# The masked seam, a two-step change of the sort's layout, 512-wide evictions and an early first sort step in an adaLN block with grouped routing

**Profiler page.** One profiled execution on the slowest core, in us unless ns is written; L12 is line 12 of the kernel. 1 busy time (PEld: TensorE's weight loads), 2 busy tenths in 40 slices (PEclk: granted clock), 3 DMA queues, 4 the chain that ended last, 5 costly groups with the idle time before them and its releaser, 6 DMA issues.

```text
span 460.9 us, 5148 instructions
## 1 busy us (share of the span) xinstructions
PE 419.8 (91%) x1636; PEld 279.7 (61%) x1636; DVE 402.1 (87%) x785; ACT 260.2 (56%) x398; POOL 260.0 (56%) x123
## 2 busy tenths in 40 slices
PE   2889998999869999999999999988569999999995
PEld 2564457546647777777777777766326565565553
DVE  5996686489989999999999999999999689997772
ACT  4218753233867787788778877775534334442420
POOL 0000218300027998899888988885647765776652
PEclk9989999999959999999999999999969999999998
DMA  8733000000059444444445777400059996991003
GB/s 251 300 111 112 1 0 2 0 1 0 1 142 242 164 183 183 184 183 182 183 182 228 274 266 263 156 0 1 1 186 318 313 313 240 344 333 52 0 1 91
DMA packets 26221, 69.01 MB, mean 150 GB/s; under 512 B 2769, under 2 KB 11601, under 8 KB 25426
## 3 DMA queue, kind: packets, MB, share of 16 engines
q1 hardware_dynamic: 21696, 66.56, 40.4%
q10 hardware_dynamic: 4498, 2.12, 1.6%
HBM read 37.21 MB, written 29.36 MB: 144 GB/s over the span
## 4 chain that ended last, share of the span: by engine, by line
DVE 52%; PE 36%; issue 7%; POOL 2%; ACT 1%; DMA 1%; SPq 0%; DVEq 0%; ACTq 0%; POOLq 0%
PE keys_ps L1703 10%; DVE keys_ps L1159 6%; DVE keys L1163 5%; DVE keys_ps L1160 5%; DVE keys L1162 5%; PE keys_ps L1551 4%; PE keys_ps L1697 3%; DVE keys_ps L1141 3%; PE keys_ps L1699 3%; PE keys_ps L1698 3%; DVE keys L1142 2%; PE keys_ps L1417 2%; POOL hid_lo L592 2%; DVE xn L898 2%; PE wide_ps L1527 2%
## 5 line engine op out<-in xcount | busy, mean ns | idle before, releaser
L576 POOL TENSOR_TENSOR held<-silu,gate 128x1024 f32<-128x1024 f32 x56 | 134.5, 2407 | 31.5 <-ACT gate L784 27.2
L592 POOL TENSOR_TENSOR hid_lo<-hid,hid_hi 128x1024 fp32r<-128x1024 f32 x31 | 73.7, 2383 | 42.0 <-ACT hid_hi L832 42.0
L781 ACT ACTIVATE silu<-wide_ps,cols_sb 128x1024 f32<-128x1024 f32 x64 | 71.6, 1119 | 32.7 <-PE wide_ps L1636 32.7
L784 ACT ACTIVATE gate<-wide_ps,cols_sb 128x1024 f32<-128x1024 f32 x64 | 71.6, 1118 | 17.1 <-PE wide_ps L1636 17.1
L832 ACT ACTIVATE hid_hi<-hid 128x1024 fp32r<-128x1024 f32 x31 | 32.8, 1058 | 71.4 <-DVE hid L1329 67.4
L1703 PE MATMUL keys_ps<-hid,wdown_sb 128*128 128x512 f32 x132 | 64.3, 613 | 7.5 <-DVE hid L1329 7.5
L1329 DVE TENSOR_TENSOR hid<-back,wide_ps 128x1024 f32<-128x1024 f32 x49 | 57.9, 1214 | 9.9 <-issue 7.3
L1634 PE MATMUL wide_ps<-h2hi,wup_hi 128*128 128x512 f32 x128 | 57.2, 447 | 2.1 <-ACT probt L744 2.1
L1634 PE MATMUL wide_ps<-h2hi,wgate_hi 128*128 128x512 f32 x128 | 51.3, 401 | 0.0
L1636 PE MATMUL wide_ps<-h2lo,wup_hi 128*128 128x512 f32 x128 | 51.0, 399 | 0.0
L1635 PE MATMUL wide_ps<-h2hi,wup_lo 128*128 128x512 f32 x128 | 50.9, 398 | 0.0
(11 more groups left out here) (258 smaller groups left out, 839.4 us busy)
## 6 DMA issues: line engine op xcount, KB each, us to landing
spill<-held SPq DMA_DIRECT2D x52, 512.0 KB, 2.6
back<-spill SPq DMA_DIRECT2D x52, 512.0 KB, 4.5
x_sb<-in_x SPq DMA_DIRECT2D x8, 256.0 KB, 5.1
tabi_sb<-in_tabi SPq DMA_DIRECT2D x1, 2048.0 KB, 11.0
gated<-probt SPq DMA_DIRECT2D x4, 512.0 KB, 7.5
out_y<-res ACTq DMA_DIRECT2D x16, 128.0 KB, 2.0
w_raw<-in_wup SPq DMA_DIRECT2D x1, 1024.0 KB, 4.7
w_raw<-in_wgate SPq DMA_DIRECT2D x1, 1024.0 KB, 6.9
```

What stands on the lines that cost most here:

```text
L576: nc.gpsimd.tensor_tensor(product_at(q).rearrange("p s c -> p (s c)"), silu[:, q % 2], gate[:, q % 2], ALU.mult).then_inc(pair_made, 1)
L592: nc.gpsimd.tensor_tensor(hid_lo[:, j % 2], hid[:, q % RING], hid_hi[:, j % 2].bitcast(F32), ALU.subtract).then_inc(low_made, 1)
L781: nc.scalar.activation(silu[:, q % 2], wide_ps[0][:, :], ACT.Silu, bias=cols_sb[:, V_UP + k:V_UP + k + 1]).then_inc(silu_ready, 1)
L784: nc.scalar.activation(gate[:, q % 2], wide_ps[1][:, :], ACT.Identity, bias=cols_sb[:, V_GATE + k:V_GATE + k + 1]).then_inc(gate_kept, 1)
```

**Starting point.**

| | us |
|---|---|
| median of 3 runs | 462.08 |
| the profiled execution, its own time | 462.67 |
| its span from first to last instruction | 460.9 |
| mean granted TensorE clock, share of full speed | 0.972 |
| busy in the span: TensorE, VectorE, ScalarE, GpSimd | 419.8, 402.1, 260.2, 260.0 |
| first merge step of the sort (`merge_pairs`) | 131.64 to 134.13 |
| first matmul of the up/gate units | 134.49 |
| last matmul of the up/gate units starts | 328.83 |
| first count's compare, last count's matmul | 309.15, 329.88 |
| first matmul of the down product | 337.74 |
| VectorE busy from 150 to 300 us | 147.62 |

**Task.**

```python
def _grouped_routing_scores(router_scores):          # [4096 tokens, 64 experts]
    T, En = router_scores.shape
    Tq = T // G                                      # G = 64, K = 16
    budget = Tq * K
    order = jnp.argsort(-router_scores, axis=0)
    sorted_vals = jnp.take_along_axis(router_scores, order, axis=0)
    group_score = sorted_vals.reshape(Tq, G, En).sum(axis=1)
    _, top_flat = jax.lax.top_k(group_score.reshape(-1), budget)
    gmask = jnp.zeros((Tq * En,), bool).at[top_flat].set(True).reshape(Tq, En)
    mask_sorted = jnp.broadcast_to(gmask[:, None, :], (Tq, G, En)).reshape(T, En)
    mask = jnp.zeros((T, En), bool).at[order, jnp.arange(En)[None, :]].set(mask_sorted)
    fs = jnp.where(mask, router_scores, 0.0)
    return fs / (fs.sum(axis=-1, keepdims=True) + 1e-06)
...
router_scores = jax.nn.softmax(xt @ Wr + br, axis=-1)
fs = _grouped_routing_scores(router_scores)
up = jnp.einsum('td,edh->teh', xt, Wup) + bup
gate = jnp.einsum('td,edh->teh', xt, Wgate) + bgate
h = jax.nn.silu(up) * gate * fs[:, :, None]
out = jnp.einsum('teh,ehd->td', h, Wdown) + fs @ bdown
```

**Patch.**

- The sort's first merge step is done for blocks 0 and 1 as soon as their turned probabilities are there, between the softmax steps; only blocks 2 and 3 come after the last block.
- The sort goes from width 8 to width 2, and from width 2 to width 1, where it went from 8 to 1. Two of the three merges that were done at width 1 are done at width 2.
- ScalarE makes half of the copy that exchanges the two partition halves, after its 52nd unit.
- The last two counting rounds compare 8 trial values instead of 16; the counts stand after eight successive half-units.
- Up and gate are computed and evicted 512 wide, one chunk after the other.
- GpSimd multiplies units 0 and 1 with the unmasked probabilities ahead of the threshold, and VectorE masks the product in one instruction. The other masked probabilities are written into PSUM, and ScalarE's rounding reads them there. Unit 3 is no longer split.
- Smaller: the exponentials have a buffer per group, ScalarE's table load and two copies change places, and one of two idle matmuls of the first half is left out.

```diff
-SPLIT = tuple(q for q in range(3, UNITS) if q % 2 == 1)
-COUNT_AFTER = (117, 118, 120, 121, 123, 124, 126, 127)
+SPLIT = tuple(q for q in range(5, UNITS) if q % 2 == 1)
+COUNT_AFTER = tuple(range(118, 126))
+SWAP_AFTER = 51
+FIRST_AFTER = (60, 61)
...
-SHIFTS = (27, 23, 19, 15, 11, 7, 3, 0)
+SHIFTS = (26, 22, 18, 14, 10, 6, 3, 0)
+TRIALS = (16, 16, 16, 16, 16, 16, 8, 8)
...
-KEEP_BUSY = 2
+KEEP_BUSY = 1
...
# GpSimd, in its loop over the units
+                if q in FIRST_AFTER:
+                    i = FIRST_AFTER.index(q)
+                    pool.wait_ge(cmp_done, 1)
+                    pool.wait_ge(scores_dup, 64)
+                    pool.wait_ge(fetched[i], 16)
+                    nc.gpsimd.tensor_tensor(flat(hid_at(i)), flat(back[:, i]), gated[:, 0:2 * CH],
+                                            ALU.mult).then_inc(first_made, 1)
...
# ScalarE
             keep_probs(2)
+            keep_probs(3)
             load_table(ACT.Silu)
-            keep_probs(3)
...
-                act.wait_ge(up_mm, q + 1)
-                nc.scalar.activation(silu[:, q % 2], wide_ps[0][:, :], ACT.Silu,
-                                     bias=cols_sb[:, V_UP + k:V_UP + k + 1]).then_inc(silu_ready, 1)
-                act.wait_ge(gate_mm, q + 1)
-                nc.scalar.activation(gate[:, q % 2], wide_ps[1][:, :], ACT.Identity,
-                                     bias=cols_sb[:, V_GATE + k:V_GATE + k + 1]).then_inc(gate_kept, 1)
+                for s in range(2):
+                    cols = slice(CH * s, CH * (s + 1))
+                    act.wait_ge(up_mm, 2 * q + s + 1)
+                    nc.scalar.activation(silu[:, q % 2, cols], bank[4 + s], ACT.Silu,
+                                         bias=cols_sb[:, V_UP + k:V_UP + k + 1]).then_inc(silu_ready, 1)
+                    act.wait_ge(gate_mm, 2 * q + s + 1)
+                    nc.scalar.activation(gate[:, q % 2, cols], bank[6 + s], ACT.Identity,
+                                         bias=cols_sb[:, V_GATE + k:V_GATE + k + 1]).then_inc(gate_kept, 1)
...
                 factors(q)
+                if q == SWAP_AFTER:
+                    act.wait_ge(half_sorted, 1)
+                    nc.scalar.copy(swapped[0:E, HT // 2:], keys_ps[E:P, HT // 2:]).then_inc(swapped_act, 1)
+                    nc.scalar.copy(swapped[E:P, HT // 2:], keys_ps[0:E, HT // 2:]).then_inc(swapped_act, 1)
...
+            for c in range(2):
+                into_psum(c)
             nc.scalar.activation(wdown_hi[:, :, :], odd_down, ACT.Copy).then_inc(wdown_high, 1)
             for c in range(2):
                 keep_high(c)
+            for c in range(2, 4):
                 into_psum(c)
...
# VectorE: the sort
             make_keys(1)
+            dve.wait_ge(keys_made, 1)
+            merge_pairs(WIDE, 0, 1)
             make_keys(2)
             normalise(3)
+            dve.wait_ge(keys_made, 2)
+            merge_pairs(WIDE, 1, 2)
             make_keys(3)
...
+            def merge_into(m, w, mem):
+
+                sv, pv = (t[:, :].rearrange("p (r l) -> p r l", l=w) for t in (mem, keys_ps))
+                top = 2 * m - 1
+                v.tensor_copy(sv[:, 0:1], pv[:, 0:1])
+                v.tensor_tensor(sv[:, 1:top:2], pv[:, 1:top:2], sv[:, 2:top:2], ALU.max)
+                link(v.tensor_tensor(sv[:, 2:top:2], pv[:, 1:top:2], sv[:, 2:top:2], ALU.min))
+
+            def merge_lanes(m, w, lanes, mem, mem_out):
+
+                src = mem[:, :].rearrange("p (r n u l) -> p n u r l", n=lanes // w // 2, u=2, l=w)
+                at = [t[:, :].rearrange("p (n u r l) -> p n u r l", u=2, r=m, l=w) for t in (keys_ps, mem_out)]
+                link(v.tensor_copy(at[0][:, :, 1], src[:, :, 1]))
+                a, b = src[:, :, 0], at[0][:, :, 1]
+                v.tensor_tensor(at[0][:, :, 0], a, b, ALU.max)
+                link(v.tensor_tensor(at[1][:, :, 1], a, b, ALU.min))
...
-            merge_pairs(WIDE)
+            merge_pairs(WIDE, 2, AH)
             m = 2
...
+            while 2 * m * WIDE <= HT:
+                merge_first(m, WIDE, keys[:, :], keys_ps[:, :], keys_ps[:, :], keys[:, :])
+                merge_steps(m, WIDE, keys)
+                if 2 * m * WIDE < HT:
+                    merge_last(m, WIDE, keys)
                 m *= 2
+            merge_into(m // 2, WIDE, keys)
+            merge_lanes(m, PAIR_WIDE, WIDE, keys, swapped)
+            merge_steps(m, PAIR_WIDE, swapped)
+            merge_last(m, PAIR_WIDE, swapped)
+            m *= 2
+            merge_first(m, PAIR_WIDE, swapped[:, :], keys_ps[:, :], keys_ps[:, :], swapped[:, :])
+            merge_steps(m, PAIR_WIDE, swapped)
+            merge_into(m, PAIR_WIDE, swapped)
+            m *= 2
+            merge_lanes(m, 1, PAIR_WIDE, swapped, keys)
+            merge_steps(m, 1, keys)
...
-            v.tensor_copy(swapped[0:E, :], keys_ps[E:P, :])
-            link(v.tensor_copy(swapped[E:P, :], keys_ps[0:E, :]))
+            dve.sem_inc(half_sorted, 1)
             half = HT // 2
+            v.tensor_copy(swapped[0:E, 0:half], keys_ps[E:P, 0:half])
+            link(v.tensor_copy(swapped[E:P, 0:half], keys_ps[0:E, 0:half]))
...
# VectorE: the seam
-                g = gated[:, CH * c:CH * (c + 1)]
-                v.scalar_tensor_tensor(out=g, in0=g, scalar=vth[:, 2:3], in1=g,
+                g = bank[4 + c % 4]
+                dve.wait_ge(gated_ps, c + 1)
+                v.scalar_tensor_tensor(out=g, in0=gated[:, CH * c:CH * (c + 1)], scalar=vth[:, 2:3], in1=g,
                                        op0=ALU.is_ge, op1=ALU.mult).then_inc(kept_ready, 1)
...
+                    if n == 0 and k < 2:
+                        dve.wait_ge(first_made, k + 1)
+                        v.scalar_tensor_tensor(out=flat(hid_at(q)), in0=gated[:, 0:2 * CH], scalar=vth[:, 2:3],
+                                               in1=flat(hid_at(q)), op0=ALU.is_ge,
+                                               op1=ALU.mult).then_inc(hid_ready, 1)
+                        if k == 1:
+                            keep(0)
+                            keep(1)
+                        continue
+                    dve.wait_ge(kept_hi_ready, 2 * n + 2)
+                    v.tensor_tensor(flat(hid_at(q)), flat(product_in(q)), wide_ps[n % 2][:, :],
+                                    ALU.mult).then_inc(hid_ready, 1)
...
-            keep(0)
-            keep(1)
             for n in range(NPAIR):
                 hidden(n)
...
# TensorE
-                for part, w_hi, w_lo, evicted, done in ((0, wup_hi, wup_lo, silu_ready, up_mm),
-                                                        (1, wgate_hi, wgate_lo, gate_kept, gate_mm)):
-                    if q >= 1:
-                        pe.wait_ge(evicted, q)
-                    for s in range(2):
-                        c = slice(CH * (2 * n + s), CH * (2 * n + s + 1))
-                        last = product3(bank[4 + 2 * part + s], w_hi[:, k], w_lo[:, k], h2hi[:, c], h2lo[:, c])
-                    last.then_inc(done, 1)
+                for s in range(2):
+                    c = slice(CH * (2 * n + s), CH * (2 * n + s + 1))
+                    for part, w_hi, w_lo, evicted, done in ((0, wup_hi, wup_lo, silu_ready, up_mm),
+                                                            (1, wgate_hi, wgate_lo, gate_kept, gate_mm)):
+                        if q >= 1:
+                            pe.wait_ge(evicted, 2 * (q - 1) + s + 1)
+                        product3(bank[4 + 2 * part + s], w_hi[:, k], w_lo[:, k], h2hi[:, c],
+                                 h2lo[:, c]).then_inc(done, 1)
                     for r, after in enumerate(COUNT_AFTER):
-                        if after == 2 * q + part:
+                        if after == 2 * q + s:
                             count(r)
```

More of the change, by code:

```diff
@@ L45 @@
 WIDE = 8
+PAIR_WIDE = 2
 FETCH_AT = 36
@@ L139, in round_bits @@
     for r, s in enumerate(SHIFTS):
-        width = (SHIFTS[r - 1] if r else 31) - s
-        bits[r] = np.minimum(np.arange(RATIO), 2 ** width - 1).astype(np.int32) << s
+        first = 1 if r == 0 else 0
+        bits[r, :TRIALS[r]] = (np.arange(TRIALS[r]) + first).astype(np.int32) << s
     return np.ascontiguousarray(np.broadcast_to(bits.reshape(1, -1), (P, bits.size)))
@@ L395, in build @@
         kept_ready = sem("kept_ready")
+        half_sorted = sem("half_sorted")
+        swapped_act = sem("swapped_act")
+        first_made = sem("first_made")
+        row_sel_ready = sem("row_sel_ready")
         kept_hi_ready = sem("kept_hi_ready")
@@ L439, in product_at, with hid_at, flat @@
             return (stay[0], stay[1], stay[2])[i // 3][:, i % 3]
+        def hid_at(q):
+            return hid[:, (q + 2) % RING]
+        def flat(view):
+            return view.rearrange("p s c -> p (s c)")
         def product_in(q):
@@ L569, in _ @@
             for q in range(UNITS):
-                pool.wait_ge(silu_ready, q + 1)
-                pool.wait_ge(gate_kept, q + 1)
```

(109 more changed lines are left out.)

38 lines of the change are left out of this document (17 added, 21 removed).

**Outcome.** Faster: a run takes 1.6% less time than it did.

The changed kernel takes 455.21 us (median of 4 runs, 454.66 to 455.71) against 462.12 us before: ratio 0.9839, 95% interval 0.9827 to 0.9852, 6.9 us faster.

A forecast was written before the change was run, and what follows sets the result against it. VectorE's sort and counting were taken to bound the time to the threshold, as long as TensorE and ScalarE keep up. Gain 8.2 + 2 - 0.5, about 9.7 us: 452.4 us, range 448.0 to 457.5.

The forecast's parts named there:

- The work taken off VectorE: Sort and counting ahead of the threshold: merge steps, swap, early merge and shorter counts together save 8.2 us.
- the merge steps: VectorE's sort: two merge steps at element width 1 become width 2, 2 x 1.6 = 3.3 us saved.
- the swap: Exchange copies in VectorE's sort: half goes to ScalarE, two 2.29 us copies are halved, 2.3 us saved.
- the early merge: Sort's first merge: half of it, 2.5 us in all, fits into waits for the turned blocks, 1.1 us saved.
- the shorter counts: VectorE's counting: two rounds with 8 trials instead of 16 halve a compare and a reduce, 1.5 us saved.
- The keeping up: Up/gate units: four ScalarE copies, 2.3 us, stay below TensorE's 2.8; TensorE's 0.31 us wait per unit should go.
- stall of some 2 us at ScalarE's swap: TensorE's up/gate units: ScalarE's swap may stall TensorE once by some 2 us, most of it hidden in the counting.
- The seam: Threshold to first down matmul: TensorE starts about 3.5 us earlier against the threshold, about 1.5 given back, net 2.
- the unit that is no longer split in two parts: Unit 3 behind the threshold, unsplit: costs 0.5 us.
- 1.5 us back at the third unit: Third hidden unit behind the threshold: needs keeps and ScalarE's rounding, which gives about 1.5 us of the earlier start back.

**Why the prediction was right in direction and too large in size.**

The forecast was 452.4 us, a gain of 9.7 us; measured are 455.21 us and 6.9. The main cause of the measured 6.9 us: the threshold that the second half of the kernel waits for is ready 9.2 us earlier (332.86 before, 323.66 after). Of this, 7.6 us come because VectorE has less to do and ScalarE's narrower evictions let TensorE's units keep up, and 1.6 because the first half ends sooner. Behind the threshold 2.2 us are lost again, as denominators that are now asked for too early cost 2.7.

**The work taken off VectorE** was forecast as 8.2 us: 3.3 for the merge steps, 2.3 for the swap, 1.1 for the early merge and 1.5 for the shorter counts. The marks of the two traces give 3.35, 2.13, 1.56 and 1.6, and 1.0 back, since VectorE waits 1.08 us for TensorE at the first count: 7.6. That the counts came out near 1.5 is partly luck: the two rounds with 8 trials took 2.15 and 2.13 us instead of about 2.7, which is 1.1 in all, and the other 0.5 came from three rounds in which VectorE had waited 0.16 us for TensorE and no longer does. With the layout change alone undone, the kernel took 460.61 us against 462.81 before, so most of the gain went; the sort got 3.6 us longer, and the rest came from ScalarE's swap, which stands behind a fixed unit and held TensorE for 5.1 us. The mechanism was right, and the sum nearly so. No run undid the split of the swap, the early merge or the shorter counts alone, so these sizes are read from the marks.

**The keeping up** was forecast as a condition: four narrow evictions per unit, 2.3 us, are shorter than TensorE's 2.8 us. That held (where ScalarE did not wait, they started 0.57 us apart), and it decided the matter. With the evictions alone made wide again the kernel took 463.87 us against 462.81, no gain at all, and VectorE stood 8.37 us for the first count. With the narrow evictions alone put into the old kernel it took 463.88 against 462.47: TensorE came early and waited 9.51 us for the sort. Neither part brings anything without the other. The forecast's stall of some 2 us at ScalarE's swap was there (2.28 us), but its cost was larger: behind it TensorE's granted clock was 0.50 for about 3 us, which held it up by another 1.4 us, and VectorE waited 1.08 us for the first count. (The 1.4 is from the trace with the denominators alone put back, where the stall was 1.43 us, the clock stayed at 1.00, and TensorE went from the stall to the first count in 18.5 us instead of 19.8.) In that trace VectorE did not wait for the first count: without the fall of the clock the stall was hidden in the counting, as forecast.

**The seam** is the step that failed. The forecast counted a net gain of 2 us behind the threshold, less 0.5 for the unit that is no longer split in two parts, because TensorE would start 3.5 us earlier against the threshold. TensorE did start 3.4 us earlier against it (4.88 us behind it before, 1.47 after), but from the threshold to the end the kernel took 130.24 us instead of 128.04, 2.2 more: the term was +1.5 and is -2.2. Two things were missed.

First, the forecast gave 1.5 us back at the third unit, and all 3.4 went: VectorE's second masking instruction took 3.39 us, not 1.25, behind GpSimd's product of the last unit, so the third hidden unit was ready 7.9 us after the threshold, as before. The forecast had read this very stop in the old kernel, where VectorE's product took 3.19 us beside GpSimd's `wdown_lo`, and did not ask what GpSimd does at that moment after the change. The Trainium skill says, in "SBUF — State Buffer", section "Who interferes with whom", that a VectorE instruction with two SBUF inputs contends with a GpSimd instruction that reads SBUF. This trace agrees: 3.39 us with two SBUF inputs, against 1.22 us for a product with one factor in PSUM that started at 341.28 beside a GpSimd subtraction (340.09 to 342.45). Without the early product the kernel took 457.28 us, and the stretch behind the threshold was 1.1 us longer, so the early start is worth about that. What the stop costs by itself is not shown, as no run takes it away alone.

Second, the change asks for the denominators of pairs 1 and 3 three to five units sooner, which the forecast did not speak of. VectorE has four buffers for hidden units and runs that far ahead of TensorE, so it stood 3.1 us twice and 1.1 us twice for sums that TensorE had not made yet, and TensorE ran out of split units: its waits for them are 7.7 us in all, and were 3.6. With the denominators alone put back the kernel took 452.25 us, and the stretch behind the threshold 127.5 us instead of 130.24: this costs 2.7 us. What is left of the seam's gain without that cost is 0.5 us (127.5 against 128.04), where 1.5 was forecast.

**The first half** was left out of the forecast: one idle matmul less and a ScalarE copy moved ahead bring the router logits 1.56 us forward. Alone in the old kernel they give 1.3 us (461.20 against 462.47). This miss and the one at the seam have opposite signs: 1.56 + 7.64 - 2.2 = 7.0 between the two traces, where the forecast had 8.2 + 1.5 = 9.7. That the total is off by less than the seam's 3.7 us is luck.

Left open: what a later unit for ScalarE's swap would save, what the unit that is no longer split costs, and why TensorE's clock fell after the stall at the swap in one trace and not in the other.

**What to carry to other kernels.**

Where two streams meet at a sequence of small exchanges, as here the counts between TensorE's units and the sort, a part that speeds up one stream was worth nothing until the other followed: price them together, and read at the first exchange who waits for whom. An engine that starts earlier gains only as far as its third or fourth piece of work comes earlier too. And where one engine runs ahead of another by a fixed number of buffers, here four units, it should not ask for a result of the one behind until that lead has passed; else the engine that feeds everything stands still.

**What the runs showed of the hardware.**

- A VectorE instruction with both inputs in SBUF and a GpSimd instruction held each other up, in both directions. The masking of unit 0 took 1.28 us; that of unit 1 took 3.39 us while GpSimd's product ran from 324.78 to 327.20, and ended 1.1 us after it. GpSimd's next subtraction, which started before that masking ended, took 3.38 us instead of the 2.45 of the kernel before:

```profile
334.06 2.45 POOL L585 TENSOR_TENSOR wdown_lo<-wdown_sb,wdown_hi 128x1024 fp32r<-128x1024 f32 x1 [1.22 <-ACT wdown_hi L834]
```

- The merge step is slower where its values lie singly: pieces of one value 16 bytes apart took 1.09 us for 511 elements, pieces of two values 32 bytes apart 0.70 us for 510. The Trainium skill, "SBUF — State Buffer", section "Door 1: The DMA port swizzle", speaks of 16-byte lines that want two hits each; the rows agree with that.
- A wait can cost TensorE more than its length. With the narrow evictions alone it stood 9.51 us, and the granted clock was 0.50 (1.2 GHz of 2.4) from 308 to 314 us; in the kernel before it was 0.50 from 334 to 340 us, in and behind a wait of 7.5. Shorter waits were followed by the same: 2.28 us in the changed kernel (0.50 from 284.5 to 287.5) and 1.58 us with the first half's lines alone (0.50 from 310 to 313). Others were not: 1.52 us in the kernel before at 310, 1.43 us with the denominators put back at 283, and 1.66 us in the changed kernel at 338 left it at 1.00. So in these traces the length of the wait alone does not decide.
